# Zero products in TensorE's waits, loads in five smaller transfers, and split weight copies, in an attention and expert kernel

### What is the reference?

```python
x = x + xattn(layernorm(x), ctx)        # linear attention with a running sum:
    # qp, kp = elu(q) + 1, elu(k) + 1;  v = values @ Wv + bv
    # out_t = qp_t . sum_{s<=t} kp_s v_s^T;  out = out / cumsum(qp);  out @ Wo + bo
x = x + ffn(layernorm(x))
    # bids = sigmoid(x @ conf_w.T + conf_b) * wealth
    # top_bids, experts = top_k(bids, 2);  weight = softmax(top_bids)
    # expert: (silu(x @ gate.T) * (x @ up.T)) @ down.T, summed with the weights
```

### What does the change do?

Three things are changed. `zeros(n, begin)` issues n matmuls of a zero matrix with 512 columns into PSUM bank 6: 4, 3 and 4 of them in a middle unit, 12, 5 and 8 in the last one, each group ahead of an instruction that waits. The unit's loads (x, context, and the weights in three transfers instead of one, each with a semaphore of its own) are issued one by one behind steps of the unit in front, and unit 1's weights no longer at the start. A single tile's copy of `w_lo` waits in SyncE's queue for the down product of the tile four earlier. One small table (`full_rows`) shares the memory of another.

```diff
--- before.py
+++ after.py
@@ -139,6 +139,7 @@
         before = sb("before", [P, E], BF16)
         earlier = sb("earlier", [P, P], BF16)
         ones_b = sb("ones_b", [P, P], BF16)
+        zero_b = sb("zero_b", [P, P], BF16)
         region = sb("region", [P, E])
         rank = sb("rank", [P, UB, E])
         place = sb("place", [P, TOP, UB, E])
@@ -262,7 +263,7 @@
         bias_made = sem("bias_made")
         x_loaded = [sem(f"x_loaded{i}") for i in range(2)]
         ctx_loaded = [sem(f"ctx_loaded{i}") for i in range(2)]
-        w_loaded = [sem(f"w_loaded{i}") for i in range(2)]
+        w_loaded = [[sem(f"w_loaded{i}_{m}") for m in range(3)] for i in range(2)]
         stats1_done = sem("stats1_done")
         mv1_done = sem("mv1_done")
         ve1_done = sem("ve1_done")
@@ -363,7 +364,7 @@
         ROUTER = 8
         N_BIAS = 9
         N_EARLY = 13
-        N_MADE = 34
+        N_MADE = 35
 
         def units(engine, body):
 
@@ -438,30 +439,44 @@
 
         @block.sync
         def _(sp):
-            def load_unit(u, par):
-
-                if not (isinstance(u, int) and u < 2):
-                    sp.wait_ge(x_loaded[par], 16 * ((u - par) // 2) if isinstance(u, int) else 16 * (u // 2))
-                sp.dma_start(x_all[:, bass.ds(u * UB, UB), :], x_tok[:, bass.ds(u * UB, UB), :]).then_inc(x_loaded[par], 16)
-                if not (isinstance(u, int) and u < 2):
+            def load_x(u):
+
+                if u >= 2:
+                    sp.wait_ge(x_loaded[u % 2], 16 * (u // 2))
+                sp.dma_start(x_all[:, bass.ds(u * UB, UB), :], x_tok[:, bass.ds(u * UB, UB), :]).then_inc(x_loaded[u % 2], 16)
+
+            def load_ctx(u):
+
+                if u >= 2:
                     sp.wait_ge(v_ps, u - 1)
-                    sp.wait_ge(k_ps, u - 1)
-                sp.dma_start(cT[par][:], ctx_t[:, bass.ds(u * NCH, NCH), :]).then_inc(ctx_loaded[par], 16)
-
-            def load_w(u, par):
-                if not (isinstance(u, int) and u < 2):
+                    sp.wait_ge(k_ps, u)
+                sp.dma_start(cT[u % 2][:], ctx_t[:, bass.ds(u * NCH, NCH), :]).then_inc(ctx_loaded[u % 2], 16)
+
+            def load_w(u, m):
+
+                if u >= 2:
                     sp.wait_ge(wlo_done, 3 * (u - 1))
-                sp.dma_start(w_raw[par][:], w_pack[bass.ds(u, 1), :, :].rearrange("o p (m i) -> p (o m) i", m=3)).then_inc(w_loaded[par], 16)
-
-            load_unit(0, 0)
+                sp.dma_start(w_raw[u % 2][:, m, :], w_pack[u, :, m * I:(m + 1) * I]).then_inc(w_loaded[u % 2][m], 16)
+
+            load_x(0)
+            load_ctx(0)
             sp.dma_start(qk_s[:], qk_pack).then_inc(qk_loaded, 16)
             sp.dma_start(vo_s[:], vo_pack).then_inc(const_loaded, 16)
-            load_w(0, 0)
-            load_unit(1, 1)
-            load_w(1, 1)
-            for u in range(2, UNITS):
-                load_unit(u, u % 2)
-                load_w(u, u % 2)
+            for m in range(3):
+                load_w(0, m)
+            load_x(1)
+            load_ctx(1)
+            for u in range(UNITS - 1):
+                if u + 2 < UNITS:
+                    load_ctx(u + 2)
+                    sp.wait_ge(scores_ps, UB * u + 2)
+                    load_x(u + 2)
+                sp.wait_ge(av_done, UB * u + 1)
+                load_w(u + 1, 0)
+                sp.wait_ge(scores_ps, UB * u + 3)
+                load_w(u + 1, 1)
+                sp.wait_ge(av_done, UB * u + 2)
+                load_w(u + 1, 2)
 
             sp.wait_ge(const_made, N_MADE)
             pad_rows = pad_row[:].unsqueeze(1).to_broadcast([P, TB, ROW])
@@ -514,7 +529,9 @@
                     sp.wait_ge(av_done, UB * UNITS)
                 col = sp.value_load(cols_at[0:1, 1 + single_tile(j):2 + single_tile(j)], min_val=0, max_val=(E - 1) * 3 * I)
                 held = single_w[j]
+                i = SINGLE_AT + j
                 sp.dma_start(held[:, 0:W1], w_hi[:, bass.ds(col, W1)]).then_inc(single_loaded[j], 16)
+                sp.wait_ge(y_ps, i - 3)
                 sp.dma_start(held[:, W1:2 * W1], w_lo[:, bass.ds(col, W1)]).then_inc(single_loaded[j], 16)
 
             def load_last(j):
@@ -657,6 +674,7 @@
             front(0)
             made(pool.iota(iota8[:], [[1, E]], base=0, channel_multiplier=0, allow_small_or_imprecise_dtypes=True))
             made(pool.memset(ones_b[:], 1.0))
+            made(pool.memset(zero_b[:], 0.0))
             made(pool.affine_select(earlier[:], ones_b[:], [[1, P]], ALU.is_gt, 0.0, base=0, channel_multiplier=-1))
             made(pool.iota(region[:], [[REGION, E]], base=0, channel_multiplier=0, allow_small_or_imprecise_dtypes=True))
             made(pool.iota(pair_id[:], [[TOP * L, UB], [1, TOP]], base=0, channel_multiplier=TOP))
@@ -733,7 +751,7 @@
         def _(act):
             def weights(u, par, m):
 
-                act.wait_ge(w_loaded[par], 16 * (u // 2) + 16)
+                act.wait_ge(w_loaded[par][m], 16 * (u // 2) + 16)
                 act.activation(w_hi[:, bass.ds(u * (3 * I) + m * I, I)], w_raw[par][:, m, :], ACT.Copy, scale=WSCALE).then_inc(whi_done, 1)
 
             def norm(dst, u, rs, shift, done):
@@ -1438,22 +1456,40 @@
                 pe.matmul(ps.rearrange("p (b e) -> p b e", b=UB), ones_b[:], before[:].unsqueeze(1).to_broadcast([P, UB, E]),
                           start=False, stop=True, skip_group_check=True).then_inc(rank_ps, 1)
 
+            def zeros(n, begin):
+
+                for _ in range(n):
+                    pe.matmul(bank[6].rearrange("p (b t) -> p b t", b=UB), zero_b[:], ones_b[:].unsqueeze(1).to_broadcast([P, UB, P]),
+                              start=begin, stop=True, skip_group_check=True)
+
             def body(u, par):
                 if last(u):
                     full_count()
                 if not first(u):
                     tail_out(u - 1)
+                if last(u):
+                    zeros(12, True)
+                if not first(u) and not last(u):
+                    zeros(4, True)
                 if not last(u):
                     front_project_k(u + 1, 1 - par)
                 if first(u):
                     front_values(1, 1)
                 scores(u, par, 1)
                 values(u, par, 0)
+                if not first(u) and not last(u):
+                    zeros(3, False)
+                if last(u):
+                    zeros(5, False)
                 if not last(u):
                     front_transpose_x(u + 1)
+                if not first(u) and not last(u):
+                    zeros(4, False)
                 scores(u, par, 2)
                 if not last(u):
                     front_project_q(u + 1)
+                if last(u):
+                    zeros(8, False)
                 if not first(u):
                     tail_x2(u - 1, 1 - par)
                 values(u, par, 1)
```

More of the change, by code:

```diff
@@ L159, in attention_moe_kernel @@
         full_passed = sb("full_passed", [1, FULL, E])
-        full_rows = sb("full_rows", [1, FULL, E])
         full_row = sb("full_row", [1, FULL])
@@ L177, in attention_moe_kernel @@
         passed_by = sb("passed_by", [1, LATER, SEGS])
+        full_rows = passed_by[:].rearrange("p t s -> p (t s)")[:, 0:FULL * E].rearrange("p (t e) -> p t e", t=FULL)
         tile_row = sb("tile_row", [1, LATER])
@@ L1113, in full_tiles @@
                 full_entry(dve.tensor_tensor(full_passed[:], full_no[:].unsqueeze(2).to_broadcast(each_full), full_to[:].unsqueeze(1).to_broadcast(each_full), ALU.is_ge))
-                full_entry(dve.tensor_tensor(full_rows[:], full_passed[:], full_step[:].unsqueeze(1).to_broadcast(each_full), ALU.mult))
-                full_entry(dve.tensor_reduce(full_row[:], full_rows[:], AX_X, ALU.add))
+                full_entry(dve.tensor_tensor(full_rows, full_passed[:], full_step[:].unsqueeze(1).to_broadcast(each_full), ALU.mult))
+                full_entry(dve.tensor_reduce(full_row[:], full_rows, AX_X, ALU.add))
                 full_entry(dve.scalar_tensor_tensor(row_at[:, 0:FULL], full_no[:], float(P), full_row[:], ALU.mult, ALU.add))
```

### What does the profiler show before the change?

How to read it: one execution, slowest core, us unless ns; L and a number is a source line. 1 busy time by engine, 2 the same in 40 slices (tenths; PEclk the granted TensorE clock), 3 DMA queues, 4 the chain that set the end, 5 groups by cost and what they waited for, 6 DMA issues and landing times.

```text
span 354.2 us, 12203 instructions
## 1 busy us (share of the span) xinstructions
PE 291.8 (82%) x4429; PEld 244.4 (69%) x4429; DVE 272.6 (77%) x749; ACT 234.9 (66%) x480; POOL 195.2 (55%) x302
## 2 busy tenths in 40 slices
PE   7677785977968687775799889999999979799970
PEld 5356574755747375564679779999899979699930
DVE  5789988897989899799577587897678646476682
ACT  3586887868778795870365957667677756477720
POOL 5801107574676767487458676777645554245540
PEclk9899899896999999695559999999999999899996
DMA  7404040512305040011033322455987962533748
GB/s 247 158 2 151 3 152 1 182 32 74 138 11 187 18 141 29 17 47 32 33 68 70 78 62 62 108 146 137 217 235 252 219 165 34 68 61 113 260 159 290
DMA packets 47721, 39.44 MB, mean 111 GB/s; under 512 B 32550, under 2 KB 39084, under 8 KB 47664
## 3 DMA queue, kind: packets, MB, share of 16 engines
q1 hardware_dynamic: 42480, 28.62, 28.8%
q0 software_dynamic: 4320, 8.47, 8.6%
q10 hardware_dynamic: 864, 1.57, 1.2%
HBM read 15.16 MB, written 12.21 MB: 77 GB/s over the span
## 4 chain that ended last, share of the span: by engine, by line
PE 43%; DVE 27%; ACT 10%; issue 9%; DMA 5%; POOL 4%; SPq 1%; POOLq 0%; ACTq 0%; DVEq 0%
DVE Pm L1025 5%; PE scores L1373 4%; PE bank L1518 4%; PE scores L1519 4%; PE scores L1520 4%; PE scores L1518 4%; PE bank L1519 4%; PE bank L1520 4%; PE bank L1540 3%; PE bank L1547 3%; PE bank L1539 3%; ACT xhat L741 3%; PE bank L1348 2%; DVE Vexp L997 2%; PE bank L1344 2%
## 5 line engine op out<-in xcount | busy, mean ns | idle before, releaser
L602 POOL DMA_INDIRECT by_expert<-token_rows,rows_to x64 | 65.9, 1030 | 32.8 <-issue 17.2
L721 POOL DMA_INDIRECT by_token<-y_sb,row_meta x55 | 56.5, 1028 | 44.7 <-ACT y_sb L890 31.9
L1278 DVE SCALAR_TENSOR_TENSOR hid<-scores,silu 128x512 f32<-128x512 f32 x71 | 48.4, 690 | 36.4 <-PE scores L1520 29.4
L899 ACT ACTIVATE silu<-bank 128x512 f32<-128x512 f32 x71 | 41.9, 595 | 26.3 <-PE bank L1520 22.6
L906 ACT ACTIVATE hid_hi<-hid 128x512 f16<-128x512 f32 x71 | 44.4, 628 | 19.7 <-DVE hid L1278 19.4
L1284 DVE TENSOR_TENSOR Kexp<-hid,hid_hi 128x512 f16<-128x512 f32 x71 | 50.0, 714 | 8.9 <-ACT hid_hi L906 6.3
L1373 PE MATMUL scores<-qT,Kexp 32*128 32x128 f32 (+1 forms) x1024 | 41.4, 305 | 17.8 <-DVE Pm L1025 14.9
L1373 PEld LDWEIGHTS scores<-qT,Kexp 32*128 32x128 f32 x1024 | 36.7, 213 | 26.7 <-DVE Pm L1025 22.1
L1025 DVE TENSOR_TENSOR Pm<-scores,causal 128x512 f32<-128x512 f32 x64 | 41.1, 684 | 7.5 <-ACT Pm L801 7.1
L1389 PE MATMUL bank<-Pm,Vexp 128*32 128x64 f32 (+1 forms) x1024 | 31.7, 272 | 5.4 <-DVE Pm L1025 5.4
L801 ACT ACTIVATE Pm<-scores 128x512 f32<-128x512 f32 x32 | 18.8, 587 | 24.2 <-PE scores L1373 24.2
(11 more groups left out here) (389 smaller groups left out, 774.7 us busy)
## 6 DMA issues: line engine op xcount, KB each, us to landing
w_raw<-in_w_pack_dram SPq DMA_DIRECT2D x8, 768.0 KB
x_all<-in_x_tok_dram SPq DMA_DIRECT2D x8, 256.0 KB, 5.2
cT<-in_ctx_t_dram SPq DMA_DIRECT2D x8, 256.0 KB
out_dram<-x_all ACTq DMA_DIRECT2D x6, 256.0 KB, 5.4
by_expert<-pad_row SPq DMA_DIRECT2D x9, 130.0 KB
by_expert<-token_rows,rows_to POOLq DMA_INDIRECT x64
token_rows<-by_token SPq DMA_DIRECT2D x2, 512.0 KB, 4.5
by_token<-y_sb,row_meta POOLq DMA_INDIRECT x55
```

The source lines that it names most:

```text
L602: pool.indirect_dma_start(by_expert, bass.IndirectOffsetOnAxis(ap=rows_to[u % 2][:, s, b:b + 1], axis=0), token_rows[u % 2][:, b, s, :], N ...
L721: pool.indirect_dma_start(by_token, bass.IndirectOffsetOnAxis(ap=number, axis=0), y_sb[:, k, s, :], None, bounds_check=NT * TOP - 1, oob_i ...
L1278: dve.scalar_tensor_tensor(hid[:, slot, :], bank[2 + slot], 1.0 / WSCALE, silu[:, slot, :], ALU.mult, ALU.mult).then_inc(hid_done, 1)
```

### How fast was the old version?

| | of the kernel before |
|---|---|
| median of three runs | 353.02 us |
| profiled execution: its time, its span | 355.98 us, 354.2 us |
| TensorE, VectorE, ScalarE, GpSimd busy | 82%, 77%, 66%, 55% |
| TensorE in 112 to 133 us: its waits named by their releasers | VectorE 1.03, 0.21, 1.34, 0.19, 1.15 us; ScalarE 0.87 us |
| TensorE busy in 200:250 and 250:300 us | 48.61 and 47.38 us |
| matmuls on the chain between 166.8 and 177.4 us | 2.03, 1.12, 1.44, 1.69, 1.96 us (sum 8.24) |
| single tile's copies, issue to landing (w_hi, w_lo) | 2.9 and 4.2 us |
| starts of xhat's norm on the chain, units 2 to 7 | 37.4, 58.3, 79.3, 101.5, 121.3, 141.1 us |

### Did it help?

Run time went down by 2.6%.

The changed kernel takes 345.17 us (median of four runs, 342.97 to 347.44) against 353.82 us for the kernel before (median of four runs, 351.54 to 356.79, three of them those of the table above). The measured ratio is 0.974, 95% interval 0.969 to 0.980 (the two medians alone give 0.976). Timed once more beside other kernels it took 345.75 us against 351.95 us, a ratio of 0.983 (0.978 to 0.988). The two intervals overlap between 0.978 and 0.980, so that the kernel is faster is clear, and that it is faster by more than 2% is not. All ratios with an interval leave out the runs that lie more than 1.5% above the fastest run of their kernel; with every run counted, the repetition gives 0.979 (means of 345.69 and 352.95 us), since the kernel before has such runs more often. The profiled execution took 342.97 us, with a span of 341.2 us.

The account below looks back on a forecast made before the run. No engine runs through a middle unit up to 182 us; TensorE sets the time from there. Gains of 3.6, about 2 and 3 us (8.6), less 1.8, loads 0 to 0.5, gave 346.2 us, range 342 to 352.

Parts of the forecast that it names:

- The main cause: Attention units: zeros in TensorE's waits hold its granted clock, averaging 0.56 in the last unit; expected to be the largest effect.
- The last attention unit: Between 166.8 and 177.4 us, the chain's 8.24 us of matmuls shrink by 1.12/1.98 if the clock holds: 3.6 us.
- The first expert products: Last values and first expert products, at half clock until 184.8 us, give about 2 us more.
- The middle units: 4, 3 and 4 zeros fit the waits; two long clock dips cost about 2.4 us each, 3 taken for both.
- The 1.8 us taken off: Subtracted from 8.6 us for zeros that overrun their waits and for other engines taking over the chain.
- Loads and copies: Spread unit loads worth 0 to 0.5 us; the held-back copy of `w_lo` in SyncE's queue about 0.
- The margin of 4 us: Spread loads in the attention units: each lands about 4 us before its use.
- The 2 us by which it might hold a gather: SyncE's queue: the held-back `w_lo` copy also holds the next tile's gather by up to 2 us.
- the lead of 12 us: Single tiles: the next tile's gather has some 12 us of lead, so holding it costs about 0.
- The slow side: Clock falls anyway; zeros cost 0.43 us each, overrunning waits: 361 us. Slower by over 2% had chance 0.04.

### Why was the prediction right, and where its steps were off?

**The main cause.** The change made the kernel faster (345.17 us against 353.82, ratio 0.974; 0.983 when repeated) because the products of zeros hold TensorE's clock at full speed through nearly all of the attention units (1.00 from 38 to 137 us and 0.98 from 150 to 171 us in the profile after, where the profile before has 0.93 from 38 to 137 us and 0.50 from 160.9 to 184.8 us). The prediction, 346.2 us within 342 to 352, said so and for this reason. Four measurements show it. With the zeros alone the kernel took 347.39 us against 352.86 (0.986), and its mean clock over the runs rose from 0.922 to 0.970. With the spread loads alone it took 1.003 times the time before, and with the copy wait alone 1.002 times, both at the old clock (0.921 and 0.923). With the whole change, but zero products of 8 columns instead of 512, it took 0.998 times, at a clock of 0.925: the gain hangs on work in the array, and neither the loads nor instructions in the waits bring it by themselves.

**The last attention unit.** The prediction took 8.24 us of matmuls on the chain at half clock and expected 3.6 us back. The profile after has the same products at full clock (32 score products in 1.12 us instead of 1.98). The stretch that holds them, from the second-last score products to the end of the last ones, fell from 10.5 to 6.9 us, which is 3.6. The mechanism and the size hold. The time from the last middle unit's norm to the first expert product fell by 4.4 us in all (40.1 to 35.7), and 0.9 of these are a VectorE instruction that happened to take 1.37 instead of 2.28 us. In the timed runs, leaving the zeros out of the last unit alone gave a ratio of 0.988 (0.983 to 0.993) instead of 0.974 to 0.983, so about 1.8 to 4.9 us by the middles of the intervals.

**The first expert products.** The prediction added about 2 us for the last values products and for them, at full clock. This term was mis-sized: about 0.2 us of it came, ahead of the end of the last values products. The first expert product now waits 1.79 us instead of 0.26 for its gathered rows, since the gather waits for GpSimd's scatters, whose pace did not change (0.96 us each and 0.30 us between two); behind that wait the first tile again starts at half clock (0.66 from 171 to 176 us). Full clock there would not have paid either: with seven zeros in that wait, and four more in each unit, the clock was 1.00, but the chain went over GpSimd's scatters and ScalarE's norm, and both kernels reached the same VectorE product at 185.6 us. That kernel took 346.58 us, a ratio of 0.980, no better than the change. The term rested on TensorE setting the time from 182 us on. In the kernel before it is busy for 142.95 of the 150.4 us from 182 to 332.4 us, and between 200 and 300 us it holds 81 us of the chain. But from 182 to 197.2 us it holds nothing of it: the chain goes over GpSimd's scatters, the norm and VectorE's product, and TensorE comes in behind them. That full clock in the first tile saves time is thus shown by no run. Rows of that chain:

```profile
185.21 0.96 POOL by_expert L602
...
194.46 1.25 ACT x2hat L741 x3
195.71 0.49 ACT silu L899
...
196.27 0.70 DVE hid L1278
...
197.21 0.28 PE bank L1518
```

**The middle units.** The prediction said that 4, 3 and 4 zeros just fit into the waits, and it counted two units in which the clock fell, at 2.4 us each, of which it took 3 us, since the profiled execution was slower than the median one. The zeros fit: the waits shrank from 1.34, 0.87 and 1.15 us to 0.48, 0 and 0.28, and every unit takes 19.7 to 19.9 us, as the undisturbed ones did before. These units were read wrongly, with nearly the right sum: only one unit took 22.2 us, and two others 20.9 and 21.0, in all 4.7 us above 19.8, where the prediction had 4.8. The profiled execution gained 5.2 us up to the last middle unit's norm. In the timed runs the share is known only roughly. Without the middle zeros the ratio is 0.984 (0.980 to 0.989), with them 0.974 and 0.983, so 0.4 to 3.5 us by the middles of the intervals. The chain of a middle unit does go over three engines, but most of it is VectorE's: of the 21 us from 112 to 133 us in the kernel before, VectorE holds 14.9, ScalarE 2.6 and TensorE 1.1 us, the last in one place:

```profile
117.77 0.71 DVE Vexp L997
...
118.52 1.14 PE bank L1344 x2
...
119.68 0.70 ACT expn L764
```

**The 1.8 us taken off** were for zeros that overrun their waits and for other engines taking over the chain. The first half had no ground: no zero product stands on the chain in the profile after, and in the two units read closely none delayed a real one by more than 0.1 to 0.2 us. The second half came: the longer wait for the gathered rows costs 1.5 us. The prediction did not say where this would happen, and it happened where it had added 2 us. That these two terms nearly cancel (2 added, 1.8 taken off, 0.2 measured less 1.5) is in part luck, and part of why the sum came within about 1 us of the measured time.

**Loads and copies.** Expected at 0 to 0.5 us and about 0. The loads by themselves do nothing (1.003). With the zeros in place they seem to be worth more than the prediction gave them: the kernel with zeros, copy wait and the old loads had a mean of 347.4 us, and three kernels timed beside it with zeros and spread loads 345.4, a difference of 2.0 us (about 0.6 to 3.5). Why is not shown. The margin of 4 us was an estimate; in the profile after, the last weight transfer of each of units 1 to 7 landed 5.2 to 7.0 us before ScalarE read it. The copy wait is nothing measurable either way: 0.981 without it, 0.983 with it. The 2 us by which it might hold a gather, and the lead of 12 us, were estimates too, and the wait held nothing: SyncE issued each copy of `w_lo` 0.12 to 0.15 us behind that of `w_hi` (0.12 to 0.49 in the profile before), and the next gather 0.19 to 0.20 us behind that, once 1.81 (0.19 to 0.21 before, once 1.08). That a wait in this queue holds what stands behind it shows in the profile before: SyncE waited up to 20.9 us ahead of a weight load, and the next x and context loads left 0.4 and 0.9 us behind it (64.50, 64.87 and 65.40 us). The profile after is also 3.4 us shorter in its expert part than the profile before (169.6 against 173.0 us). The profiles of the other kernels lie there between 168.8 and 174.8 us. The two with all the zeros but without the copy wait have 171.7 and 172.7 there, those with all the zeros and the copy wait 169.2 to 170.7; but the timed runs show no such difference, so this is put down to no part of the change.

**The slow side.** The prediction's way to 361 us was that the clock falls all the same and each zero then costs 0.43 us. It did not come to that with 512-column zeros at their full number. Short falls did remain: in the changed kernel from about 147.7 to 151 us, and, with zeros, copy wait and the old loads, in one middle unit, which took 21.2 us instead of 19.8.

### What carries over to other kernels?

When a profile shows an engine-bound chain whose matmuls take about twice the time of the same shape elsewhere (here 1.98 against 1.12 us), read the granted clock of that stretch (here 0.50) before anything else, and count the half-clock time only where it stands on the chain. Wide products of zeros in waits that TensorE has anyway cost nothing measurable here (the middle units took 19.7 to 19.9 us with all of them and with half), and are an edit of a few lines; try half as many as fit, which here did as well as all (0.980). Once the clock is up, ask which engine now releases the next stage: here it was GpSimd's scatters, and a further rise of the clock from 0.972 to 0.978 bought no time that could be measured. And measure the other parts of a change again once the main one is in: the spread loads gave nothing alone (1.003) and about 2 us beside the zeros.

### What did the runs show that was not expected?

- The clock also fell where all waits were short. In the middle units of the kernel before no wait of TensorE was longer than 1.34 us, and still whole stretches ran at half clock (0.50 from 82.4 to 89.2 us), in some units and not in others of the same shape. That goes with scatter between runs of one kernel: the fastest of 31 runs of the kernel before, 349.35 us, had a mean clock of 0.934, the slowest, 358.42 us, one of 0.907, and over all 31 about 2 us went with 0.01 of mean clock.
- Few products did for the middle units: with one 512-column product at each of three waits their clock was 1.00, with four, three and four products of 8 columns 0.93, each in one profiled execution. In the last unit six products in all were too few (0.66).
- The time does not follow the mean clock step by step: in the first expert tile 1.00 for 0.66 saved nothing, since TensorE was not on the chain there. The first rise, from 0.922 to 0.952, gave ratios of 0.985 (a quarter of the zeros) and 0.984 (none in the middle units). The next, to 0.972 with the whole change, gave 0.974 and 0.983, and 0.978 with more zeros gave 0.980; differences this small are within the intervals.
- A part that is worth nothing by itself can be worth something beside another: the spread loads, 1.003 alone, made about 2 us with the zeros in.
